# Respacing attention sets, long ScalarE operations and product order in an eight-core attention and ternary-FFN layer

## Chip, cores and metric

One Trainium2 chip, all eight cores, each with its own eighth of the tokens and no exchange between them. The metric is the device time in microseconds (us) of the slowest core, median over runs. Engines are named as in the profile: PE (TensorE matmul), PEld (its weight load), DVE (VectorE), ACT (ScalarE), POOL (GpSimd), SP (SyncE, here only a DMA queue).

## What is computed

The input has 2 x 8192 tokens of 2048 features; a core takes 2048 tokens. Per token the attention mixes the 16 heads of that one token (a 16 x 16 matrix), not the tokens. `_quantize` divides by the mean absolute weight, rounds and clips to -1, 0, 1.

```python
xn = _layernorm(x, axis=-1)
q, k, v = (xn @ W.T).reshape(B, S, 16, 128)        # for Wq, Wk, Wv
scores = einsum('bshd,bsgd->bshg', q, k) / sqrt(128)
s = einsum('bshg,bsgd->bshd', softmax(scores), v).reshape(B, S, 2048) @ Wo.T
hidden = sigmoid(xn @ Q(w1).T) * (xn @ Q(w2).T)    # h = 5632, Q = _quantize
g = silu(hidden @ Q(w3).T)
out = x + s * g
```

## The kernel before, in words

**Products and steps.** Every large matrix product is done by a two-by-two block scheme with seven products in place of eight. A *step* (an entry `n` of `subs`) makes one tile of four output blocks of 128 x 512 from seven products; a product (`product(n, pos)`, L712 to L788) is a run of 8 matmuls of 128x128 by 128x512 into one PSUM bank, 11 in the down projection. The left operands are seven blocks (four of the weights and three sums of them), the right ones seven as well. The tables `LBLK`, `RBLK`, `PBANK` (and `..._D` for the down projection) give for each position 0 to 6 which left block, which right block and which of banks 0 to 4.

**Slots.** One product is one *slot*, number 7n + pos. There are 180 steps, 1260 slots: steps 0 to 47 are q, k, v; 48 to 135 gate and up in turn (22 column groups, two steps each: `g`, `g`, `u`, `u`); 136 to 151 the output projection `o`; 152 to 179 the down projection `d`, in seven outer steps k of four (j = 0 to 3). A *unit* is the steps that share a left operand: two steps, 14 slots, in all that matters here. `Plan.fill` (L99 to L273) writes for every slot lists of further tasks for PE, DVE, ACT and POOL, and a time-sorted list for SP. Each engine walks its lists in order of slots and waits on semaphores, so whatever waits at the head of a queue holds all that is behind it. In a slot, DVE's `combine` and ACT's `snapshot` of this slot come ahead of the listed tasks, and PE's product too.

**Around a step.** ACT copies three results out of PSUM: `snapshot` (L1212 to L1227) of bank 0 after product 0 (`sn[0]`), of bank 2 after product 2 (3 in the down projection; `sn[2]`), and of bank 0 again after product 4 (`sn[1]`, the *third snapshot*, L1227). Product 4 and the next step's product 0 reuse bank 0 and wait for the snapshots before them. DVE's `combine` (L939 to L989) adds them: one operation in slot 1, three in slot 5 (L982, L984, L986), one in slot 6.

**Weights.** Each half of a unit's weights (1 MB, f32) is loaded by SP into one of two buffers `wf`. ACT casts it (`cast`, L1190; gate and up: scaled and rounded to integer, L1209, into `lbi`), in slots 1 and 3 of the unit before. DVE forms the sums (`left_sum`, L902 to L937): for gate and up first the clip of `lbi` (k = -1, L910), then four sums, in slots 4, 4, 6, 7, 9; for q, k, v, o four sums directly from `wf` in 3, 5, 7, 9, which keep both buffers until they end. The first product of the unit (position 0) waits for all of them. During gate and up, 44 pieces of w3 pass through the same two buffers twice: first to sum absolute values (`a3`, one every 4 slots, L1258), then to be quantized (`ec` on ACT, L1264; `el`, `eo`, `ei` on DVE; stored by POOL as `d_w3p`), 33 of them in gate and up and 11 in the output projection, there in slots 9 and 11 of a pair of steps.

**Attention.** It runs in the gaps of gate and up: 64 *sets* of four 128x128 problems, each a chain over the engines (L164 to L185): `S` on PE (mask and scores, L815, L819) in slot a, `mx` (DVE) a+1, `ex` (exponentials, ACT) a+2, `nm` (divide by the row sums, DVE, four operations, L1059) a+3, `T` on PE (transposes of v and of `eb`, L832, L835) a+5, `tv` (copy to `tt`, DVE, L1067) a+6, `AV` on PE (L845) a+7, `ao` (ACT) a+8. Set i starts in slot A0 + 9 i. Four sets share 128 tokens, whose k is loaded and gathered by POOL in two halves (`kl`, `kg`, L633); S of the next four waits for both. Beside it gate's tanh (`th`) and its affine step (`gt`, slot 9, L1296) run on ACT, `hv` on DVE, `he` on POOL.

**Down projection.** The seven right blocks lie in `rb`. Blocks 0 to 3 of an outer step are loaded (`rl`, 1.4 MB each, L520), blocks 4 to 6 are differences made by DVE (`en`, L1149, which also changes block 3), in slots 6 to 9 of the outer step's last group (j = 3). A buffer is reloaded when the products of that last group that read it are done: block 0 after product 1, block 1 after 2, block 3 after 4; block 2 has two buffers and comes early. For outer steps that complete an output quadrant, DVE (`ca`, `ml`), ACT (`si`), POOL (`pa`, `xa`) finish the result, x and s are loaded by SP and the output is stored by POOL.

Of the kernel before, what the change touches and what calls it, by code (L numbers as in the profile page):

```python
# [31 lines left out]
LBLK_D = (0, 1, 5, 2, 4, 6, 3)  # L32
RBLK_D = (0, 1, 6, 3, 5, 2, 4)
PBANK_D = (0, 1, 3, 2, 0, 2, 4)
# [10 lines left out]
SET_SLOTS = 9  # L45
# [3 lines left out]
class Plan:  # L49
# [49 lines left out]
    def fill(self):  # L99
# [14 lines left out]
        for z, ui, pc in prep_at:  # L114
# [49 lines left out]
        A0 = 7 * self.gv0 + 12  # L164
        for i in range(64):
            a = A0 + SET_SLOTS * i
# [3 lines left out]
            dve[a + 3].append(("nm", i))  # L170
            pe[a + 5].append(("T", i))
            dve[a + 6].append(("tv", i))
            pe[a + 7].append(("AV", i))
            act[a + 8].append(("ao", i))
            if i % 4 == 3:
                if i < 63:
# [4 lines left out]
                    pool[a + 6].append(("vl", i // 4 + 1))  # L181
                pool[a + 8].append(("aost", i // 4))
            elif i % 4 == 1 and i < 60:
                pool[a + 1].append(("kl", i // 4 + 1, 0))
        self.att_end = A0 + SET_SLOTS * 63 + 8  # L185
# [7 lines left out]
        i3 = (self.gam3_at - A0) // SET_SLOTS  # L193
        at = A0 + SET_SLOTS * i3 + 8
        self.gam3_set = i3 + 1
# [4 lines left out]
        for n, (kind, j, s, ui) in enumerate(self.subs):  # L200
            m = 7 * n
            if kind == "g":
# [4 lines left out]
                act[m + 9].append(("gt", n))  # L207
# [9 lines left out]
            elif kind == "d":  # L217
                late = 1 if s == 4 else 0
                end = 7 * self.nsub + 1
                for c, a in ((0, 2), (1, 6), (3, 6), (2, 7)):  # L220
                    if s in (2, 3, 4):
                        pool[m + a].append(("pa", n, c))
                    if s in QUAD:
                        dve[m + a + late].append(("ca", n, c))
                        act[m + a + late].append(("si", n, c))
                        dve[min(m + a + late + 1, end)].append(("ml", n, c))
                        pool[min(m + a + late + 1, end)].append(("xa", n, c))
# [53 lines left out]
def build_program():  # L281
# [155 lines left out]
    def right(k, q):  # L437
        return rb2[k % 2] if q == 2 else rb[q]
# [12 lines left out]
    def sync_program(e):  # L451
# [17 lines left out]
        for _, task in pl.sp:  # L469
# [33 lines left out]
            elif task[0] == "rl":  # L503
# [11 lines left out]
                else:  # L515
                    e.wait_ge(s_p, 7 * (pl.d0 + 4 * k - 1) + {0: 1, 1: 2, 3: 4}[q])
# [179 lines left out]
    def tensor_program(e):  # L696
# [15 lines left out]
        def product(n, pos):  # L712
# [3 lines left out]
            if pos == 0 and n > 0:  # L716
                e.wait_ge(s_snap, 3 * n)
            elif pos == 1 and n > 0:
                e.wait_ge(s_cc, 5 * n - 4)
            elif pos == 2 and n > 0:  # L720
                e.wait_ge(s_cc, 5 * n - 3 if kind == "d" else 5 * n - 2)
            elif pos == 3 and n > 0:
                e.wait_ge(s_cc, 5 * n - 2 if kind == "d" else 5 * n - 3)
            elif pos == 4:
                e.wait_ge(s_snap, 3 * n + 1)
            elif pos == 5:
                e.wait_ge(s_snap, 3 * n + 2)
            elif pos == 6 and n > 0:
                e.wait_ge(s_cc, 5 * n)
            if kind == "d":  # L730
# [15 lines left out]
                bank_no, nk = PBANK_D[pos], 11  # L746
            else:
# [5 lines left out]
                bank_no, nk = PBANK[pos], 8  # L753
# [21 lines left out]
            for i in range(nk):  # L775
                if kind == "d":
                    lt = left[:, i, LBLK_D[pos], :]
                    rt = right(s, RBLK_D[pos])[:, i, :]
# [72 lines left out]
    def vector_program(e):  # L851
# [87 lines left out]
        def combine(n, pos):  # L939
# [10 lines left out]
            if pos == 1:  # L950
# [23 lines left out]
                e.wait_ge(s_p, 7 * n + 2)  # L974
                e.wait_ge(s_snap, 3 * n + 1)
# [33 lines left out]
        for m in range(pl.nslot + 2):  # L1009
            if m < pl.nslot:  # L1010
                combine(m // 7, m % 7)
            for task in pl.dve[m]:
# [40 lines left out]
                elif what == "nm":  # L1053
# [4 lines left out]
                    for g in range(4):  # L1058
# [314 lines left out]
```

## Time and profile before

| | us |
|---|---|
| median of 3 runs (3028.06 to 3229.77) | 3034.32 |
| the profiled execution | 3033.51 |
| its span on the slowest core (cores: 2991.6 to 3032.0) | 3032.0 |
| PE busy | 2580.2 (85%) |
| DVE busy | 1758.1 (58%) |
| ACT busy | 1290.2 (43%) |
| POOL busy | 853.1 (28%) |
| mean granted TensorE clock | 0.937 |

The span runs from the first to the last instruction of core 1; the execution's own time is 1.5 us longer. A busy share counts time with an instruction in the engine; waits on semaphores are idle time. Matmuls overlap in PE, so the distance between starts, not the duration of one, says what a matmul costs.

### The profile page before, as it was taken

The page shows a single profiled execution, that of the slowest core. Times are in us where ns is not written, and L with a number is a line of the kernel's source. Part 1 is how long each engine was busy: PE and PEld are TensorE (multiplying, and loading weights), DVE is VectorE, ACT ScalarE, POOL GpSimd, SP SyncE. Part 2 cuts the span into 40 slices and gives each one's busy share as a digit, 9 for nine tenths or more (in the row PEclk, how much of TensorE's full clock was granted, in tenths as well). Part 3 has the DMA queues.
Part 4 walks back from the last instruction along what each step waited for, and adds up shares of the span by engine and source line. Part 5 has one row for each costly group of instructions (what it writes and reads, how often), then busy time and mean ns, then how long its engine had stood idle before and what let it go on. Part 6 is the DMA issues. An engine that isn't in the chain of part 4 may idle for free.

```text
span 3032.0 us, 39120 instructions; the slowest of 8 cores (2991.6 to 3032.0 us)
## 1 busy us (share of the span) xinstructions
PE 2580.2 (85%) x11888; PEld 1147.4 (38%) x11888; DVE 1758.1 (58%) x2589; ACT 1290.2 (43%) x1915; POOL 853.1 (28%) x776
## 2 busy tenths in 40 slices
PE   4668999999898898888988888888968799799777
PEld 1223444444344344433433333434423343343233
DVE  5764343444455545767778666767666536435666
ACT  4314555565566575544554444555422211011112
POOL 4320011111133323342333333322411102334534
PEclk7889999999999999999999998999989999899899
DMA  8438999997577666566665666666667557546785
GB/s 141 97 124 259 325 313 318 305 321 251 177 245 247 234 226 215 180 193 182 182 200 179 179 179 190 188 174 189 210 199 204 180 168 220 176 143 215 212 240 159
DMA packets 164508, 632.25 MB, mean 209 GB/s; under 512 B 15568, under 2 KB 71504, under 8 KB 117712
## 3 DMA queue, kind: packets, MB, share of 16 engines
q1 hardware_dynamic: 111248, 453.36, 46.5%
q0 software_dynamic: 53056, 176.38, 21.5%
q8 instruction: 101, 1.65, 0.2%
q14 instruction: 103, 0.84, 0.1%
HBM read 503.66 MB, written 134.41 MB: 210 GB/s over the span
## 4 chain that ended last, share of the span: by engine, by line
PE 39%; DMA 20%; DVE 16%; issue 14%; ACT 6%; POOL 3%; DVEq 1%; SPq 1%; ACTq 0%; POOLq 0%
PE bank L785 36%; DMA wf<-w 5%; DMA wf<-wk 4%; DMA rb<-d_h 3%; ACT lbi L1209 2%; DMA wf<-wq 2%; DMA wf<-wv 2%; DVE lb L937 1%; DVE lb L910 1%; DVE rb L1149 1%; POOL xx L687 1%; DVE lb L931 1%; DVE we L1096 1%; DVE we L1100 1%; DVE sn L982 1%
## 5 line engine op out<-in xcount | busy, mean ns | idle before, releaser
L785 PE MATMUL bank<-xr,lb 128*128 128x512 f16 x7616 | 1757.6, 391 | 101.5 <-DVE lb L937 56.2
L785 PEld LDWEIGHTS bank<-xr,lb 128*128 128x128 bf16 x7616 | 753.2, 100 | 1022.1 <-issue 222.1
L785 PE MATMUL bank<-rb,l 128*128 128x512 f16 x2024 | 468.5, 394 | 67.5 <-DVE rb L1149 31.8
L1217 ACT COPY sn<-bank 128x512 f32<-128x512 f32 x180 | 105.2, 584 | 524.3 <-PE bank L785 519.5
L785 PEld LDWEIGHTS bank<-rb,l 128*128 128x128 fp8e4 x2024 | 202.1, 101 | 332.1 <-issue 113.9
L982 DVE TENSOR_TENSOR sn<-sn,bank 128x512 f32<-128x512 f32 x180 | 123.2, 684 | 290.4 <-ACT sn L1227 289.6
L785 PE MATMUL bank<-aop,lb 128*128 128x512 bf16 x896 | 206.7, 393 | 53.5 <-ACT sn L1227 36.9
L1222 ACT COPY sn<-bank 128x512 f32<-128x512 f32 x180 | 105.1, 584 | 303.7 <-PE bank L785 303.7
L1209 ACT ACTIVATE lbi<-wf,sml 128x2048 int16<-128x2048 f32 x88 | 176.5, 2006 | 28.6 <-DMA wf<-w 28.6
L1227 ACT COPY sn<-bank 128x512 f32<-128x512 f32 x180 | 104.8, 582 | 181.5 <-PE bank L785 181.2
L687 POOL TENSOR_TENSOR xx<-xx,ys 128x512 f32<-128x512 f32 x64 | 109.6, 1712 | 237.4 <-DVE ys L1168 235.9
L1251 ACT ACTIVATE ab<-ab 128x2048 f32<-128x2048 f32 x88 | 168.3, 1913 | 0.0
L785 PEld LDWEIGHTS bank<-aop,lb 128*128 128x128 bf16 x896 | 89.1, 101 | 170.9 <-issue 75.7
L1301 ACT ACTIVATE ys<-ys 128x512 f32<-128x512 f32 x64 | 39.9, 630 | 250.8 <-DVE ys L1160 195.9
L910 DVE TENSOR_SCALAR lb<-lbi 128x4096 bf16<-128x4096 int16 x44 | 57.4, 1304 | 141.9 <-ACT lbi L1209 141.8
L600 POOL TENSOR_TENSOR hxa<-cbh 128x512 f16<-128x512 f16 x42 | 55.4, 1318 | 279.7 <-DVE cbh L1074 252.9
L1290 ACT ACTIVATE thb<-thb 128x512 f16<-128x512 f16 x176 | 109.8, 632 | 36.3 <-DVE thb L984 33.3
L928 DVE TENSOR_TENSOR lb<-wf,wf 128x1024 bf16<-128x1024 f32 x36 | 45.9, 1276 | 134.8 <-DMA wf<-wk 57.3
L1273 ACT ACTIVATE eb<-bank,sml 128x128 bf16<-128x128 f32 x256 | 90.3, 368 | 71.9 <-DVE sml L1052 71.9
L633 POOL COPY kg<-kraw 128x1024 bf16<-128x1024 bf16 x32 | 66.4, 2075 | 190.7 <-PE bank L819 139.5
L1264 ACT ACTIVATE wfi<-wf,sml 128x2048 int16<-128x2048 f32 x44 | 88.3, 2007 | 71.0 <-DMA wf<-w 70.9
L657 POOL DMA_DIRECT2D d_w3p<-we x44 | 27.1, 616 | 308.0 <-DVE we L1102 258.4
(124 smaller groups left out, 3010.5 us busy)
## 6 DMA issues: line engine op xcount, KB each, us to landing
wf<-w SPq DMA_DIRECT2D x176, 1024.0 KB, 6.2
ab<-w SPq DMA_DIRECT2D x88, 1024.0 KB, 12.7
rb<-d_h SPq DMA_DIRECT2D x25, 1408.0 KB, 13.6
d_w3p<-we POOLq DMA_DIRECT2D x44, 784.0 KB, 6.6
l<-d_w3p SPq DMA_DIRECT2D x28, 1232.0 KB, 8.1
wf<-wq SPq DMA_DIRECT2D x24, 1024.0 KB, 9.8
d_h<-cbh POOLq DMA_DIRECT2D x44, 512.0 KB, 4.6
wf<-wk SPq DMA_DIRECT2D x16, 1024.0 KB, 13.6
```

The lines of the kernel that those rows point to most:

```text
L687: e.tensor_tensor(out=xx[i % 6][:], in0=xx[i % 6][:], in1=ys[n % 2][:, c, :], op=Alu.add).then_inc(s_xa, 1)
L785: m_ = e.matmul(out=bank[bank_no][:], lhsT=lt, rhs=rt, start=(i == 0 and pos not in (4, 5)), stop=(i == nk - 1), skip_group_check=True)
L910: e.tensor_scalar(out=L[:, 0:4, :], in0=lbufi(pi)[:], scalar1=1.0, scalar2=-1.0, op0=Alu.min, op1=Alu.max).then_inc(s_pv, 1)
L982: e.tensor_tensor(out=sn[3][:], in0=sn[1][:], in1=bank[3][:], op=Alu.add).then_inc(s_cc, 1)
L1209: e.activation(out=lbufi(pi)[:, 2 * half:2 * half + 2, :], in_=src[:], func=Act.Copy, scale=inv[:, col:col + 1]).then_inc(s_cast, 1)
L1217: e.copy(out=sn[0][:], in_=bank[0][:]).then_inc(s_snap, 1)
L1222: e.copy(out=sn[2][:], in_=bank[2][:]).then_inc(s_snap, 1)
L1227: e.copy(out=sn[1][:], in_=bank[0][:]).then_inc(s_snap, 1)
L1251: e.activation(out=ab[k % NAB][:], in_=ab[k % NAB][:], func=Act.Abs, accum_out=gacc[:, k:k + 1]).then_inc(s_abd, 1)
L1264: e.activation(out=wfi[i % 2][:, 0:2048], in_=wf[i % 2][:].rearrange("p a b -> p (a b)"), func=Act.Copy, scale=inv[:, 2:3]).then_inc(s_ec, 1)
L1273: m_ = e.activation(out=eb[:, g, :], in_=bank[5][:, g * 128:(g + 1) * 128], func=Act.Exp, scale=ISQ, bias=nm2[:, g:g + 1], accum_out=rs[:, ...
L1290: e.activation(out=tc, in_=tc, func=Act.Tanh, scale=0.5).then_inc(s_th, 1)
```

## The change

1. Attention sets are spaced by a frame of 35 slots for four sets (offsets 0, 7, 16, 25; before 9 apart), and within a set `nm`, `T`, `tv`, `AV`, `ao` move to a+4, a+7, a+8, a+11, a+12 (before a+3, a+5, a+6, a+7, a+8). The first set starts in slot 16 of the stage and not 12. POOL's tasks `vl` and `aost` move along.
2. `nm` scales `eb` by one tensor_tensor with the four reciprocals broadcast, not by four tensor_scalar.
3. For gate, up and o weights the casts move to slots 4 and 5, the sums to 6, 7, 8, 9, 10 (gate, up) or 5, 6, 7, 8 (o); `gt` to slot 11; the `a3` operations to slots 0, 7, 12, 13, 20, 21, 26 of every 28; the quantizing of w3 to a frame of 35 slots (0, 12, 26), in the output projection to slots 11 and 13. q, k and v keep their slots.
4. In the down projection bank 1 is filled first and bank 0 second; in the last group (j = 3) the order of the products is different again, and blocks 1, 3, 0 are reloaded after products 1, 2, 3. Snapshots, combines and bank waits follow. `late` becomes 2 for k = 4, and `ml`, `xa` come two slots after `ca` and not one.

```diff
-LBLK_D = (0, 1, 5, 2, 4, 6, 3)
-RBLK_D = (0, 1, 6, 3, 5, 2, 4)
-PBANK_D = (0, 1, 3, 2, 0, 2, 4)
+LBLK_D = ((1, 0, 5, 2, 4, 6, 3), (1, 2, 0, 5, 4, 6, 3))
+RBLK_D = ((1, 0, 6, 3, 5, 2, 4), (1, 3, 0, 6, 5, 2, 4))
+PBANK_D = ((1, 0, 3, 2, 0, 2, 4), (1, 2, 0, 3, 0, 2, 4))
...
-SET_SLOTS = 9
+FRAME = (0, 7, 16, 25)
+FRAME_SLOTS = 35
...
-            a = (1, 2) if single else (1, 3)
+            a = (1, 2) if single else ((1, 3) if units[ui][0] in "qkv" else (4, 5))
...
-                b = (2, 3, 4, 5) if single else (3, 5, 7, 9)
+                b = (2, 3, 4, 5) if single else ((3, 5, 7, 9) if units[ui][0] in "qkv" else (5, 6, 7, 8))
...
-                b = (4, 4, 6, 7, 9)
+                b = (6, 7, 8, 9, 10)
...
-            at = z0 + 5 + 4 * k
+            at = z0 + 28 * (k // 7) + (0, 7, 12, 13, 20, 21, 26)[k % 7]
...
-        self.gam3_at = z0 + 4 * 44 + 3
-        e0 = self.gam3_at + 18
+        self.gam3_at = z0 + 28 * 6 + 10
+        e0 = z0 + 28 * 7
         for k in range(44):
-            at = e0 + 23 * k // 2 if k < NPRE else 7 * self.o0 + 14 * ((k - NPRE) // 2) + 9 + 2 * ((k - NPRE) % 2)
+            at = e0 + 35 * (k // 3) + (0, 12, 26)[k % 3]
+            if k >= NPRE:
+                at = 7 * self.o0 + 14 * ((k - NPRE) // 2) + 11 + 2 * ((k - NPRE) % 2)
...
-        A0 = 7 * self.gv0 + 12
-        for i in range(64):
-            a = A0 + SET_SLOTS * i
+        A0 = 7 * self.gv0 + 16
+        sets = [A0 + FRAME_SLOTS * (i // 4) + FRAME[i % 4] for i in range(64)]
+        for i, a in enumerate(sets):
...
-            dve[a + 3].append(("nm", i))
-            pe[a + 5].append(("T", i))
-            dve[a + 6].append(("tv", i))
-            pe[a + 7].append(("AV", i))
-            act[a + 8].append(("ao", i))
+            dve[a + 4].append(("nm", i))
+            pe[a + 7].append(("T", i))
+            dve[a + 8].append(("tv", i))
+            pe[a + 11].append(("AV", i))
+            act[a + 12].append(("ao", i))
...
-                act[m + 9].append(("gt", n))
+                act[m + 11].append(("gt", n))
...
-                late = 1 if s == 4 else 0
+                late = 2 if s == 4 else 0
...
-            sp.append((7 * n3 + 1, ("rl", k, 0)))
-            sp.append((7 * n3 + 2, ("rl", k, 1)))
-            sp.append((7 * n3 + 4, ("rl", k, 3)))
+            sp.append((7 * n3 + 1, ("rl", k, 1)))
+            sp.append((7 * n3 + 2, ("rl", k, 3)))
+            sp.append((7 * n3 + 3, ("rl", k, 0)))
...
-                    for g in range(4):
-                        m_ = e.tensor_scalar(out=eb[:, g, :], in0=eb[:, g, :], scalar1=rr[:, g:g + 1], scalar2=None,
-                                             op0=Alu.mult)
-                    m_.then_inc(s_nm, 1)
+                    e.tensor_tensor(out=eb[:], in0=eb[:], in1=rr[:].unsqueeze(2).broadcast_to([128, 4, 128]),
+                                    op=Alu.mult).then_inc(s_nm, 1)
...
-                        e.wait_ge(s_p, 7 * n3 + 3 if k else 7 * n3)
+                        e.wait_ge(s_p, 7 * n3 + 4 if k else 7 * n3)
...
+            kind, j, _, _ = subs[n]
+            first, second = ((2, 1) if j == 3 else (1, 3)) if kind == "d" else (0, 2)
```

## Rows read from the trace of the kernel before

**Rows 1.** Windows by stage: us, then busy us and count per engine, PEclk, DMA, GB/s
```profile
core 1: us, PE busy (x) PEld busy (x) DVE busy (x) ACT busy (x) POOL busy (x), PEclk, DMA share, GB/s
0.00:778.20 778.20, 648.53 (x2817) 279.72 (x2818) 384.21 (x430) 371.20 (x423) 133.16 (x138) 0.93 0.80 243
778.20:2181.40 1403.20, 1226.15 (x6021) 563.01 (x6019) 900.70 (x1644) 763.41 (x1270) 468.91 (x410) 0.95 0.65 198
2181.40:2441.40 260.00, 206.55 (x898) 89.06 (x897) 158.68 (x220) 68.71 (x73) 37.01 (x51) 0.92 0.68 209
2441.40:3016.70 575.30, 498.93 (x2157) 215.57 (x2155) 307.01 (x291) 85.05 (x146) 207.92 (x172) 0.93 0.64 193
...
```
**Rows 2.** Waits of PE, 778.2 to 2181.4 us: total us, times, longest us
```profile
PE bank L845 <- DVE tt L1067: 100.5, 38, 7.2
PE bank L835 <- DVE eb L1059: 55.7, 25, 6.5
PE bank L815 <- POOL kg L633: 10.3, 2, 5.9
...
```
**Rows 3.** Timeline of PE, 1566 to 1586 us: start, us, operation, count
```profile
1566.66 3.62 PE L785 MATMUL bank<-xr,lb 128*128 128x512 f16 x16
...
1570.83 8.80 PE L785 MATMUL bank<-xr,lb 128*128 128x512 f16 x40
...
1579.93 3.62 PE L785 MATMUL bank<-xr,lb 128*128 128x512 f16 x16
1585.16 0.38 PE L845 MATMUL bank<-tt 128*128 128x128 bf16 x4 [1.62 <-DVE tt L1067]
1585.38 3.62 PE L785 MATMUL bank<-xr,lb 128*128 128x512 f16 x16
```
**Rows 4.** Timeline of PE behind a longer wait (in brackets: idle before)
```profile
985.79 0.38 PE L845 MATMUL bank<-tt 128*128 128x128 bf16 x4 [2.04 <-DVE tt L1067]
986.01 5.30 PE L785 MATMUL bank<-xr,lb 128*128 128x512 f16 x16
```
**Rows 5.** Waits of DVE, 778.2 to 2181.4 us
```profile
DVE lb L910 <- ACT lbi L1209: 138.3, 36, 8.1
```
**Rows 6.** Groups of DVE: shapes, count, busy us, mean ns of one, idle before
```profile
L1059 DVE TENSOR_SCALAR eb<-eb,sml 128x128 bf16<-128x128 bf16 x256 | 65.3, 324 | 7.6 <-DVE sml L1056 0.9
L986 DVE TENSOR_TENSOR cbb<-sn,sn 128x512 bf16<-128x512 f32 x64 | 44.4, 694 | 0.0
```
**Rows 7.** Timeline of a pair of steps in the output projection
```profile
2222.55 5.13 PE L785 MATMUL bank<-aop,lb 128*128 128x512 bf16 x16 [6.79 <-ACT sn L1227]
...
2242.70 1.22 DVE L937 TENSOR_TENSOR lb<-wf,lb 128x1024 bf16<-128x1024 f32 x1
...
2244.30 1.72 SPq L475 DMA_DIRECT2D wf<-w  x2
...
2255.57 2.00 ACT L1264 ACTIVATE wfi<-wf,sml 128x2048 int16<-128x2048 f32 x1 [11.88 <-DMA wf<-w]
...
2258.40 5.96 PE L785 MATMUL bank<-aop,lb 128*128 128x512 bf16 x16 [8.48 <-ACT sn L1227]
```
**Rows 8.** PE's timeline and the chain of waits, change to outer step k=2
```profile
2596.03 7.53 PE L785 MATMUL bank<-rb,l 128*128 128x512 f16 x22 [9.85 <-DMA rb<-d_h]
2608.46 3.95 PE L785 MATMUL bank<-rb,l 128*128 128x512 f16 x11 [4.90 <-DVE rb L1149]
...
2580.12 24.94 DMA rb<-d_h
...
```
**Rows 9.** Waits of PE, down projection and first stage
```profile
PE bank L785 <- DVE rb L1149: 31.8, 14, 4.9
...
PE bank L785 <- DVE lb L937: 56.2, 9, 18.0
```
**Rows 10.** Windows: a stretch of the first stage, and the large stage's last 981 us
```profile
300.00:450.00 150.00, 141.70 (x653) 63.23 (x651) 62.41 (x80) 87.33 (x100) 16.80 (x24) 1.00 0.98 317
...
1200.00:2181.40 981.40, 852.56 (x4192) 392.00 (x4189) 686.37 (x1240) 489.03 (x833) 336.39 (x298) 0.94 0.63 184
```
**Rows 11.** DMA issues of the w1, w2, w3 weights: count, KB each, median us to landing
```profile
wf<-w SPq DMA_DIRECT2D x176, 1024.0 KB, 6.2
```

More of the change, by code:

```diff
@@ L180, in fill @@
                     pool[a + 4].append(("kg", i // 4 + 1, 1))
-                    pool[a + 6].append(("vl", i // 4 + 1))
-                pool[a + 8].append(("aost", i // 4))
+                    pool[a + 8].append(("vl", i // 4 + 1))
+                pool[a + 12].append(("aost", i // 4))
             elif i % 4 == 1 and i < 60:
                 pool[a + 1].append(("kl", i // 4 + 1, 0))
-        self.att_end = A0 + SET_SLOTS * 63 + 8
+        self.att_end = sets[63] + 12
         pool[7 * self.gv0].append(("kl", 0, 0))
@@ L191, in fill @@
         pool[7 * self.gv0 + 8].append(("kg", 0, 1))
-        i3 = (self.gam3_at - A0) // SET_SLOTS
-        at = A0 + SET_SLOTS * i3 + 8
-        self.gam3_set = i3 + 1
+        i3 = min(i for i in range(64) if sets[i] + 8 >= self.gam3_at)
+        at = sets[i3] + 8
+        self.gam3_set = i3
         dve[at].append(("gam", 1))
@@ L223, in fill @@
                     if s in QUAD:
[L224 to L227, printed above, removed]
+                        dve[min(m + a + late, end)].append(("ca", n, c))
+                        act[min(m + a + late, end)].append(("si", n, c))
+                        dve[min(m + a + late + 2, end)].append(("ml", n, c))
+                        pool[min(m + a + late + 2, end)].append(("xa", n, c))
         for k, z in ((2, 0), (3, 10)):
@@ L714, in product @@
             m = 7 * n + pos
-            if pos == 0 and n > 0:
-                e.wait_ge(s_snap, 3 * n)
-            elif pos == 1 and n > 0:
+            last_of_four = kind == "d" and j == 3
+            bank_no = PBANK_D[j == 3][pos] if kind == "d" else PBANK[pos]
+            if bank_no == 0 and pos < 4:
+                if n > 0:
+                    e.wait_ge(s_snap, 3 * n)
+            elif bank_no == 1 and n > 0:
                 e.wait_ge(s_cc, 5 * n - 4)
[L720 to L723, printed above, removed]
+            elif bank_no == 2 and pos < 4 and n > 0:
+                e.wait_ge(s_cc, 5 * n - 2)
+            elif bank_no == 3 and n > 0:
+                e.wait_ge(s_cc, 5 * n - 3)
             elif pos == 4:
-                e.wait_ge(s_snap, 3 * n + 1)
+                e.wait_ge(s_snap, 3 * n + (2 if last_of_four else 1))
             elif pos == 5:
-                e.wait_ge(s_snap, 3 * n + 2)
+                e.wait_ge(s_snap, 3 * n + (1 if last_of_four else 2))
             elif pos == 6 and n > 0:
@@ L776, in product @@
                 if kind == "d":
-                    lt = left[:, i, LBLK_D[pos], :]
-                    rt = right(s, RBLK_D[pos])[:, i, :]
+                    lt = left[:, i, LBLK_D[j == 3][pos], :]
+                    rt = right(s, RBLK_D[j == 3][pos])[:, i, :]
                 elif kind == "o":
@@ L949, in combine @@
             oc = [HSLOT[c] for c in range(4)] if kind in "gu" else range(4)
-            if pos == 1:
+            four = kind == "d" and j == 3
+            if pos == (2 if four else 1):
                 if n >= 2 and kind in "qkvo" and subs[n - 2][0] in "qkvo":
@@ L973, in combine @@
                         e.wait_ge(s_xa, ob_of[n - 2, 2] + 1)
-                e.wait_ge(s_p, 7 * n + 2)
-                e.wait_ge(s_snap, 3 * n + 1)
+                e.wait_ge(s_p, 7 * n + pos + 1)
+                e.wait_ge(s_snap, 3 * n + (2 if four else 1))
                 e.tensor_tensor(out=out[:, oc[0], :], in0=sn[0][:], in1=bank[1][:], op=Alu.add).then_inc(s_cc, 1)
@@ L1212, in snapshot @@
         def snapshot(n, pos):
-            if pos == 0:
+            kind, j, _, _ = subs[n]
+            first, second = ((2, 1) if j == 3 else (1, 3)) if kind == "d" else (0, 2)
+            if pos == first:
                 if n > 0:
                     e.wait_ge(s_cc, 5 * n - 4)
-                e.wait_ge(s_p, 7 * n + 1)
+                e.wait_ge(s_p, 7 * n + pos + 1)
                 e.copy(out=sn[0][:], in_=bank[0][:]).then_inc(s_snap, 1)
-            elif pos == (3 if subs[n][0] == "d" else 2):
+            elif pos == second:
                 if n > 0:
```

8 lines of the change are left out of this document (4 added, 4 removed).

## The prediction

> **What bounds the kernel now.** I read the stretches first: the span cut where the first matmul of the next stage starts. They show the matmul engine (PE) busy in 87% of the gate/up/attention stage (1226.15 of 1403.2 us), 79% of the output projection and 87% of the down projection [rows 1]. No other engine passes 64% there (VectorE, 900.70 of 1403.2), and the DMA share is 0.64 to 0.68. So PE sets the pace and what can be won is its idle time, 177.1, 53.5 and 76.4 us, plus what the clock loses.
>
> Next I read PE's waits of the large stage. The second half of an attention set causes nearly all of them: AV waits for the copy `tt` 100.5 us in 38 waits, the transposes wait for `eb` 55.7 us in 25 [rows 2]. Then the timeline of PE, which gives the floor. Sixteen, then 40 matmuls of products stand between start times that make one matmul 0.2158 us (9.10 - 0.47 for 40, below), so a slot (a product of 8) is 1.726 us. A set adds to its slots: S 4.17 - 3.45 = 0.72, T 9.10 - 8.63 = 0.47, AV 0.22, together 1.41 us [rows 3]. The stage has 616 slots and 64 sets: 1063 + 90 = 1153 us, and took 1403.2. The excess of 250 is 177 of idle and 73 of slow matmuls. The slow ones follow the stalls: behind a wait of 2.04 us sixteen matmuls take 5.30 us, against 3.62 elsewhere [rows 3, 4]; the matmuls run at the lower of the two clock levels, 1.2 instead of 2.4 GHz, for part of that. A stall therefore costs about 1 + 73/177 = 1.41 times its length.
>
> **The sets' steps farther apart.** Between T and AV lie two products now (a+6, a+7) and four afterwards (a+8 to a+11); T itself moves from a+5 to a+7. Each wait gets 3.45 us more room. The waits for `tt` average 2.6 us and the longest is 7.2; those for `eb` 2.2 and 6.5 [rows 2]. Only the ones over 3.45 us can survive by their own lateness: if a quarter of them averages 2 us beyond, 16 of 63 leave about 32 us. What is queued behind each step changes too. VectorE meets `mx` of set i+1 right behind `tv` of set i when sets are 7 slots apart, so a late T also delays the next set's exponentials; but T is issued on PE before S there, and four products follow. GpSimd's queue moves along: between the S of a frame's fourth set and the next frame's first lie ten slots (17.3 us) instead of nine, for a gather, a load and a second gather; PE's 10.3 us for `kg` in two waits [rows 2] shrink with it. The loads that SP issues for casts are asked for six slots ahead as before, and what holds them is the free buffer.
>
> **ScalarE's long operations behind the third snapshot.** The casts of gate, up and o weights move from slots 1 and 3 to 4 and 5 of the unit, the clamp `k=-1` from 4 to 6, the last sum from 9 to 10. Nothing is added; the long operations no longer stand in front of the snapshots of slots 2 and 4. VectorE now waits 138.3 us in 36 times for `lbi` [rows 5]: it reaches the clamp in slot 4 while the second cast is queued in slot 3 behind snapshots. That blocking delays `nm`, `tv` and the combines, hence is part of why `tt` is late. With clamp and cast as many slots apart but no snapshot between them, I take it to halve. The cover of the sums shrinks from 5 to 4 slots (6.9 us) before the next unit's first product; if it is gone, the fourth rival happens.
>
> **Four scalings become one.** Per set, four TENSOR_SCALAR cost 65.3/64 = 1.02 us on VectorE; the new one has no row of its own. The nearest row is a two-input TENSOR_TENSOR on 128x512 with f32 inputs, 0.69 us [rows 6]. From the rows it lies between half and the whole of the old cost; taking 0.69, VectorE saves 0.33 x 64 = 21 us of busy time, and PE gets 0.3 us earlier an `eb` it mostly no longer waits for: 0 to 5 us, counted as 0.
> The Trainium skill (VectorE: DVE Perf Modes, What auto-detection actually checks) speaks against this edit: a two-source operation is packed only if every tensor is 16-bit with step 1, while a single-source one can use both ports; here the second source is f32 and repeated. By that page's one element a cycle the operation would take some 0.69 us (estimate, with its fixed start), and not half: the same sum.
>
> **Sum of the large stage.** I leave 32 us of long waits, 5 for `kg` (10.3 now; S of set 0 moves 4 slots later), 13 for everything that a stage with less slack newly shows: 50 us idle, times 1.41 = 71. The stage ends at 1153 + 71, rounded up for the a3 stretch to 1233: **-170 us**. Bounds: waits gone entirely but 10 us, -235; only the half of them, -100.
>
> **The output projection.** Sixteen steps of 7 slots are 193.4 us and took 260.0. Within a pair of steps the last sum of the weights ends at 2243.92; only then are the two `wf` buffers free, the loads of `e` go out at 2244.30, and ScalarE, already at `ec` in slot 9, stands 11.88 us until 2255.57, with the third snapshot (slot 11) queued behind it; PE waits 8.48 us for it and the pair lasts 2258.40 - 2222.55 = 35.9 us, not 24.2 [rows 7]. Now sums stand in slots 5 to 8 (the last behind the combine of slot 8, so 9 x 1.726 + 0.7 + 1.2, near 17.4 us of the pair), `ec` in 11 and 13 behind that snapshot. Load 10.5 us, `ec` 2, the next cast's load 7, then cast and four sums 8: a ring of about 28.5 us. So six pairs still lose 4.3 each, 26 us, plus 7 at the start for VectorE's `ats`, plus 6 of clock: 232. **-28 us**, from -10 (the ring is really 32) to -45.
>
> **The down projection.** 28 steps of 77 matmuls: 465 us; it took 575.3. At the change to k=2, `rb` 0 comes first and PE waits 9.85 us for it, the last of three loads lands 24.94 us after its issue at 2580.12, then VectorE's `en` operations of 3.1 us chain into PE's waits (4.90, and more behind) [rows 8]. The new order frees `rb` 1, 3, 0 after products 1, 2, 3 instead of 0, 1, 3 after 1, 2, 4. The last issue is 2.4 us earlier, and `rb` 3, on which the `en` chain hangs, is second in the queue. But now `rb` 0, the third, is needed by product 1. Applied to k=2 with the same landings (2596, 2605, and the second put at 2600): product 0 waits the same 9.85, product 1 waits 6.7, product 2 starts at 2607.4 instead of 2608.46, and the two later `en` waits (some 4.4 us) go: 5 us won. Of six changes three are of this kind (15 us), three small ones (2 to 7 us idle each) lose their waits for `en` (31.8 us over all [rows 9]), 10 us, and the clock gives 5. The steps with k=4 get `late` 2 on VectorE, ScalarE and GpSimd: no operation more. In every step bank 0 is refilled by product 1 instead of 0, so the third snapshot has a slot more. The tail is unchanged but for 0.7 us. **-30 us**, from 0 (loads merely swap places) to -55.
>
> **Forecast.** The profiled execution took 3033.51 us (span 3032.0), 0.8 below the median of 3034.32, which I ignore. 3033.5 - 170 - 28 - 30 = **2806 us**. The first stage (778.2 us [rows 1]) stays: but for its last unit, its casts keep slots 1 and 3.
>
> **Rivals.**
> First, VectorE takes PE's place. In the stretch after the a3 operations [rows 10] it was busy 686.37 of 981.4 us, 0.70, and work comes in bursts (combine, clamp, four sums, `e` sums in slots 5 to 10). If 0.72 were the most that this order sustains, (686 - 14)/0.72 = 933, the stage would shrink by 48 there and some 27 before: 3033.5 - 75 - 58 = 2900. For it: the share is already high and the bursts stay. Against it: the mean lateness of 2.6 us is below the new room of 3.45 [rows 2].
> Second, the bunched a3 operations. At slots 18 to 21 of a frame of 28, ScalarE has cast, gate, cast, a3, a3 on two `wf` buffers whose refill lands 6.2 us after its issue [rows 11]. By hand the a3 of slot 20 ends 5 us late, and slots 25 and 26 lose 4.6 us together; 6.3 frames x 4.6 x 1.41 = 41: 2847. For it: the refill is real; against: old a3 waits on DMA were short.
> Third, density itself lowers the clock. If everything from 778.2 us on (2806 - 778 - 15 of tail = 2013 us) ran at 0.92, the lowest mean in rows 1, instead of the 0.98 that my 1.41 implies: 2013 x 0.065 = 131 more, 2937. Against it stands 300 to 450, where PE is busy 94% at a granted clock of 1.00 with all eight cores in the same stage [rows 10].
> The Trainium skill (TensorE: Matmul & The Clock Gate, the paragraph on the peak-current limiter) says that dense matmuls on three cores of a die bring 13/16 of the full clock; by that the same stretches would take a fifth more. The trace at 1.00 disagrees, which is why this rival gets little.
> Fourth, slower: the left operand comes too late. The gate/up stage has 44 unit boundaries; sums now end in slot 10 of 14. If VectorE runs more than 6.9 us behind there, PE's first product of the unit waits. In the first stage such waits were 56.2 us in 9 [rows 9], 6.2 each; x 1.41 = 8.8, at 40 boundaries 350: 3156. It decides from a mean lag above four slots. Against it: outside rows 2 the stage has only 177.1 - 166.5 = 10.6 us of idle for all its other waits together, those for `lb` among them.
>
> **How the numbers follow.** Forecast 0.66, VectorE 0.15, a3 bunches 0.12, clock 0.02, late operands 0.03, anything else near no change 0.02. The range must cover the stage bounds: downward 2806 - 56 (part of the 65, 17 and 25 that the bounds allow), upward to the first rival: 2750 to 2905. Faster by over 2% (below 2973, about what a measurement of this kernel can tell): 0.93; within 2%: 0.04; slower: 0.03.
>
> **What would show it.** Right: waits for `tt` and `eb` under 40 us together, VectorE's wait for `lbi` under 70, PE's share of the large stage above 0.94 at a clock of 0.98, the o waits under 30 us, no `ec` in front of a late third snapshot, in the down stage a new wait for `rb` at product 1. Wrong: waits for `lb` at unit boundaries, waits for `sn` in the first 176 slots of over 40 us, or a dense stage at a granted clock below 0.93.

## The result, and the profile after

| | before | after |
|---|---|---|
| median of 3 runs, us | 3034.32 | 2998.16 (2904.16 to 3033.08) |
| profiled execution, us | 3033.51 | 2904.16 |
| its span, us | 3032.0 (core 1) | 2902.6 (core 7) |
| ratio of undisturbed runs | | 0.959 [0.955, 0.963] |

The change makes the kernel 4% faster. Two of the three runs of after had one die at a lower clock (0.88 to 0.91, against 0.95 to 0.96 on the other), so the median says too little, and everything below goes by undisturbed runs. The forecast of 2806 us lies 98 us below the 2904.16 of the profiled execution. That one is still 0.8 us inside the range, which ended at 2905; the two others that the ratio rests on, 2905.56 and 2912.55 us, lie above it.

The windows of after, cut where those of before were [rows 1]:

```profile
core 7: us, PE busy (x) PEld busy (x) DVE busy (x) ACT busy (x) POOL busy (x), PEclk, DMA share, GB/s
0.00:780.50 780.50, 650.25 (x2818) 279.65 (x2819) 384.72 (x430) 371.74 (x423) 133.66 (x138) 0.93 0.80 242
780.50:2071.80 1291.30, 1189.47 (x6021) 557.19 (x6020) 910.66 (x1451) 761.56 (x1270) 466.44 (x407) 0.98 0.70 214
2071.80:2316.10 244.30, 205.22 (x898) 88.85 (x897) 158.59 (x220) 67.89 (x73) 38.43 (x54) 0.94 0.74 226
2316.10:2887.10 571.00, 490.90 (x2157) 213.25 (x2155) 317.70 (x291) 85.39 (x146) 208.56 (x172) 0.94 0.62 194
```

The stages change by +2.3, -111.9, -15.7 and -4.3 us (forecast 0, -170, -28, -30). In the large stage PE's idle time falls from 177.1 to 101.8 us (forecast 50). Its busy time falls by 36.7 with the same matmuls: fewer of them run slowly. PE's waits in that stage [rows 2]:

```profile
PE bank L841 <- DVE eb L1065: 41.8, 25, 5.0
PE bank L851 <- DVE tt L1072: 34.3, 10, 5.0
PE bank L791 <- ACT sn L1229: 15.4, 8, 3.2
PE bank L791 <- ACT sn L1224: 9.7, 7, 2.8
PE bank L821 <- POOL kg L636: 0.2, 1, 0.2
```

`tt` fell from 38 waits to 10, but these 10 average 3.4 us: they aren't the tail of an even lateness. Waits for `sn`, 25.1 us together, have grown: all waits before other than those for `tt`, `eb` and `kg` came to 10.6. Nothing waits for `lb`. The waits of DVE [rows 5] and of ACT, with those for a piece of w3 (`wfi`):

```profile
DVE sn L989 <- ACT sn L1234: 107.9, 45, 5.1
DVE lb L916 <- ACT lbi L1214: 56.7, 35, 5.1
DVE we L1090 <- ACT wfi L1271: 49.3, 17, 6.6
DVE we L1090 <- DMA d_w3p<-we: 17.1, 6, 5.8
```
```profile
ACT wfi L1271 <- DMA wf<-w: 49.8, 15, 6.6
ACT wf L1265 <- DMA wf<-w: 40.5, 19, 4.6
```

The waits for a piece were there before, but much smaller:

```profile
DVE we L1085 <- ACT wfi L1264: 28.1, 14, 4.3
```
```profile
ACT wfi L1264 <- DMA wf<-w: 10.6, 6, 3.5
```

The timeline around one of the ten `tt` waits tells what they are:

```profile
1308.49 3.90 ACT L1214 ACTIVATE lbi<-wf,sml 128x2048 int16<-128x2048 f32 x2
...
1310.57 2.22 SPq L478 DMA_DIRECT2D wf<-w  x2
...
1319.03 2.00 ACT L1271 ACTIVATE wfi<-wf,sml 128x2048 int16<-128x2048 f32 x1 [6.64 <-DMA wf<-w]
...
1321.20 0.69 DVE L1090 TENSOR_SCALAR we<-wfi 128x2048 bf16<-128x2048 int16 x1 [6.63 <-ACT wfi L1271]
...
1323.28 0.68 DVE L1072 COPY tt<-bank 128x1024 bf16<-128x1024 bf16 x1
...
1324.21 0.38 PE L851 MATMUL bank<-tt 128*128 128x128 bf16 x4 [4.75 <-DVE tt L1072]
```

Read it from the top. The two casts of a unit (slots 4 and 5) run back to back and use up both `wf` buffers. Only then can the next loads go out (1310.57). The `ec` stands in the slot of the second cast or two slots behind it, so ScalarE stands 6.64 us for the load, VectorE 6.63 for ScalarE, `tt` comes late, and PE waits 4.75. Such stalls come back at 1631.20 (4.11) and 1936.03 (4.33), and for `eb` at 1291.80 (5.00), 1599.83 (4.99) and 1905.27 (5.00): 305 to 308 us apart. The pieces lie in a frame of 35 slots, the casts in one of 14; the two repeat together after 70 slots, and with the 28 slots of a column group of gate and up after 140. The groups of PE's instructions from 1291.80 to 1599.83 count 1,120 product matmuls, 8 to a slot: exactly 140 slots. Within a unit the pieces fall on slots 0, 12, 12, 7, 5, 5: half lie 5 to 7 slots in, right behind the casts.

In the output projection PE waits for another snapshot than before, in the fifth product (position 4) of a pair and no longer in its first:

```profile
PE bank L791 <- ACT sn L1224: 26.3, 8, 8.6
PE bank L791 <- DVE cbb L991: 11.6, 4, 9.5
```

From one of these waits to the next, 2119.61 to 2154.61, a pair of steps takes 35.0 us [rows 7]; the next take 27.2, 32.1, 32.3 and 28.4:

```profile
2138.56 0.33 SPq L478 DMA_DIRECT2D wf<-w  x1
...
2139.10 0.85 SPq L523 DMA_DIRECT2D rb<-d_h  x1
...
2140.11 0.34 SPq L478 DMA_DIRECT2D wf<-w  x1
...
2144.97 2.00 ACT L1271 ACTIVATE wfi<-wf,sml 128x2048 int16<-128x2048 f32 x1 [8.66 <-DMA wf<-w]
...
2151.99 2.00 ACT L1271 ACTIVATE wfi<-wf,sml 128x2048 int16<-128x2048 f32 x1 [5.02 <-DMA wf<-w]
...
2153.90 0.56 ACT L1224 COPY sn<-bank 128x512 f32<-128x512 f32 x1
...
2154.61 1.87 PE L791 MATMUL bank<-aop,lb 128*128 128x512 bf16 x4 [8.62 <-ACT sn L1224]
```

`ec` in slot 13 holds no third snapshot, but the first one of the next pair (L1224). Its load lands 11.9 us after its issue, and a 1.4 MB `rb` block goes out between the two pieces.

In the down projection the loads of `rb` cost more (23.2 us before), the chain of `en` less [rows 9], and the waits for the snapshot of bank 2 (L1229) have grown, from 12.6 us in 3:

```profile
PE bank L791 <- DMA rb<-d_h: 37.0, 9, 10.6
PE bank L791 <- ACT sn L1229: 28.7, 11, 7.4
PE bank L791 <- DVE rb L1154: 11.7, 7, 2.6
```

The change to k=2 [rows 8] has four waits, of 16.0 us together:

```profile
2472.91 4.85 PE L791 MATMUL bank<-rb,l 128*128 128x512 f16 x11 [10.57 <-DMA rb<-d_h]
2479.73 7.28 PE L791 MATMUL bank<-rb,l 128*128 128x512 f16 x33 [1.96 <-DMA rb<-d_h]
2489.35 4.91 PE L791 MATMUL bank<-rb,l 128*128 128x512 f16 x22 [2.34 <-DVE rb L1154]
2495.41 4.91 PE L791 MATMUL bank<-rb,l 128*128 128x512 f16 x22 [1.15 <-DVE rb L1154]
```

All 11 waits for L1229 come in the outer steps that complete an output. Five are of 1.8 us, and this is one of them:

```profile
2414.72 4.15 DVE L1173 TENSOR_TENSOR ys<-ys,ss 128x512 f32<-128x512 f32 x3
...
2418.79 2.13 DVE L1165 TENSOR_TENSOR ys<-ys,accA 128x512 f32<-128x512 f32 x1
...
2421.02 0.63 ACT L1308 ACTIVATE ys<-ys 128x512 f32<-128x512 f32 x1 [7.00 <-DVE ys L1165]
...
2421.55 0.57 ACT L1229 COPY sn<-bank 128x512 f32<-128x512 f32 x1
...
2422.26 2.53 PE L791 MATMUL bank<-rb2b,l 128*128 128x512 f16 x11 [1.80 <-ACT sn L1229]
```

With `ml` two slots behind `ca`, three `ml` (4.15 us) run ahead of the next `ca` (L1165). The sigmoid `si` (L1308) waits 7.00 us for that `ca`, with the snapshot queued behind it.

### The profile page after: what moved, and what is told of

Read it like the earlier page. It is cut to its first block, busy times and chain, and to the rows that moved or that the text cites. A ratio compares the mean times of both kernels' runs of the same rounds, so it can differ in the third digit from the quotient of the medians.

```text
span 2902.6 us, 38928 instructions; the slowest of 8 cores (2870.1 to 2902.6 us)
## 1 busy us (share of the span) xinstructions
PE 2535.9 (87%) x11888; PEld 1138.9 (39%) x11888; DVE 1778.2 (61%) x2397; ACT 1288.4 (44%) x1915; POOL 853.2 (29%) x776
## 4 chain that ended last, share of the span: by engine, by line
PE 38%; DMA 23%; DVE 14%; issue 12%; ACT 8%; POOL 3%; SPq 1%; DVEq 1%; ACTq 0%; POOLq 0%
PE bank L791 36%; DMA wf<-w 7%; DMA wf<-wk 4%; DMA rb<-d_h 3%; DMA wf<-wv 3%; ACT lbi L1214 2%; DMA d_w3p<-we 2%; DMA xs<-x 2%; POOL xx L690 1%; DVE lb L943 1%; DMA wf<-wq 1%; DVE we L1101 1%; ACT wfi L1271 1%; DVE we L1105 1%; DVE lb L937 1%
## 5 line engine op out<-in xcount | busy, mean ns | idle before, releaser
L791 PE MATMUL bank<-xr,lb 128*128 128x512 f16 x7616 | 1728.6, 387 | 114.9 <-DVE lb L943 57.0
L791 PE MATMUL bank<-rb,l 128*128 128x512 f16 x2024 | 458.0, 388 | 66.0 <-DMA rb<-d_h 37.0
L1224 ACT COPY sn<-bank 128x512 f32<-128x512 f32 x180 | 105.3, 585 | 410.4 <-PE bank L791 410.0
L1229 ACT COPY sn<-bank 128x512 f32<-128x512 f32 x180 | 105.2, 584 | 199.1 <-PE bank L791 196.0
L1308 ACT ACTIVATE ys<-ys 128x512 f32<-128x512 f32 x64 | 39.5, 630 | 213.1 <-DVE ys L1165 158.7
L1090 DVE TENSOR_SCALAR we<-wfi 128x2048 bf16<-128x2048 int16 x44 | 37.2, 845 | 109.0 <-ACT wfi L1271 91.9
L983 DVE TENSOR_TENSOR cbb<-sn,bank 128x512 bf16<-128x512 f32 x64 | 43.9, 685 | 96.9 <-PE bank L791 89.9
```

The source lines that it names most:

```text
L791: m_ = e.matmul(out=bank[bank_no][:], lhsT=lt, rhs=rt, start=(i == 0 and pos not in (4, 5)), stop=(i == nk - 1), skip_group_check=True)
L1224: e.copy(out=sn[0][:], in_=bank[0][:]).then_inc(s_snap, 1)
L1229: e.copy(out=sn[2][:], in_=bank[2][:]).then_inc(s_snap, 1)
```

## The experiments

The edits are shown against the changed kernel, and `...` marks what is left out. Stage times come from each run's own profiled execution, on its slowest core; they scatter, the more so in d, where the eight cores of one execution lie 9 to 27 us apart. **S to o** is the distance from the first set's S to the first o product; for kernels whose first set starts in slot 12 instead of 16, four slots (6.9 us) are taken off. **o** runs to the first d product, with the wait ahead of it in brackets; **d** from its first to its last product.

| run | ratio [95%] | S to o | o | d |
|---|---|---|---|---|
| before | 1 | 1368 | 260 | 575 |
| after | 0.959 [0.955, 0.963] | 1262 | 244 | 571 |
| e1 | 0.968 [0.966, 0.970] | 1275 | 265 | 564 |
| e2 | none | 1388 | 247 | 579 |
| e3 | 0.948 [0.943, 0.953] | 1199 | 279 (14.5) | 562 |
| e4 | 0.964 [0.954, 0.974] | 1262 | 248 | 572 |
| e5 | 0.946 [0.941, 0.950] | 1204 | 281 (15) | 547 |
| e6 | 0.947 [0.944, 0.949] | 1209 | 275 (14) | 562 |
| e7 | 0.946 [0.943, 0.950] | 1205 | 277 (14) | 570 |
| e8 | 0.962 [0.959, 0.965] | 1255 | 266 (12) | 567 |
| e9 | 0.972 [0.968, 0.976] | 1288 | 272 (11) | 562 |
| e10 | 0.948 [0.946, 0.951] | 1244 | 242 | 561 |
| e12 | 0.962 [0.942, 0.981] | 1290 | 248 | 559 |

The means over the eight cores of the same executions check these figures. S to o: before 1361, after 1256, e1 1268, e2 1387, e3 1205, e8 1252, e9 1285, e10 1240, e12 1288. o: before 264.5, after 245.8, e3 273.3, e8 266.4, e10 244.7.

**e1: the spacing and the order of products alone.** Casts, sums, `gt`, `a3`, `ec`, `nm`, `late` and `ml` are as before.

```diff
-            a = (1, 2) if single else ((1, 3) if units[ui][0] in "qkv" else (4, 5))
+            a = (1, 2) if single else (1, 3)
...
-            at = e0 + 35 * (k // 3) + (0, 12, 26)[k % 3]
+            at = e0 + 23 * k // 2
```

> The changed kernel with the long ScalarE operations, the four scalings and late/ml as before: only the sets' spacing and the product order of the down projection are new. Theory A (the spacing alone takes most of the waits for tt and eb): gate/up/attention stage 1310 to 1340 us against 1403 before and 1291 after, waits for tt and eb together under 90 us. Theory B (the casts in front of the snapshots made tt late, spacing is secondary): stage above 1360 us. Output projection as before, about 260 us. Down projection: if the new order alone is worth what its waits say, about 560 us, below the 571 of after, because the ml operations stand one slot after ca.

S to o is 1275 us, 93 below before, and the whole large stage takes 1304.9, a little under the 1310 to 1340 expected. PE's waits in its large stage:

```profile
PE bank L841 <- DVE eb L1066: 37.8, 16, 5.0
PE bank L791 <- ACT sn L1236: 24.7, 10, 6.2
PE bank L791 <- DVE lb L916: 15.7, 8, 4.0
PE bank L851 <- DVE tt L1074: 11.2, 8, 2.3
```

The spacing alone brings most of the gain. With the casts in their old places the third snapshot (L1236) and `lb` become late; with them moved, other waits take their place, worth 13 us less.

**e2: the long operations alone,** with `late` 2 and `ml` two slots behind; sets, `nm` and order as before.

```diff
+        sets = [A0 + 9 * i for i in range(64)]
...
+            pe[a + 5].append(("T", i))
+            dve[a + 6].append(("tv", i))
+            pe[a + 7].append(("AV", i))
```

> The changed kernel with sets 9 slots apart, the four scalings and the old product order: only the long ScalarE operations' slots and late/ml of the down projection are new. Theory A: the large stage stays at 1370 to 1400 us, because AV still follows T after two products. Theory B: it falls below 1340 us. Output projection about 244 us as after, since nothing else touches it. Down projection slower than before: 575 plus 16 steps times about 1.8 us, some 590 us, if ml two slots after ca holds ScalarE's snapshot up; 575 if not.

There is no ratio for it; its lowest time is 3036.49 us, that of before beside it 3026.04. S to o is 20 us longer than before, and the large stage, with 1423.5 us, lies above both expectations: `eb` and `tt` cost PE 98.3 and 86.0 us. o is 13 shorter, as expected; d takes 579, near the lower of its two figures. Alone the new places cost time in the large stage; with the wider sets (after against e1) they gain 13, together with the new form of `nm`, which e4 shows to be worth nothing there.

**e12: the wider steps without the frame.** Sets 9 apart again, T and AV at a+7 and a+11.

```diff
-        sets = [A0 + FRAME_SLOTS * (i // 4) + FRAME[i % 4] for i in range(64)]
+        sets = [A0 + 9 * i for i in range(64)]
```

> The changed kernel with sets 9 slots apart (as before) instead of the frame of 35 with offsets 0, 7, 16, 25, but with the wider steps inside a set (nm, T, tv, AV, ao at a+4, 7, 8, 11, 12, first set in slot 16), and ml/xa one slot after ca. It separates the two halves of the respacing. If the room between T and AV (four products instead of two) is what brought the gain, the distance from the first S to the first o product stays near the changed kernel's 1261.7 us: 1250 to 1275. Rival: the gain came from the frame, which keeps the sets at fixed places of a pair of steps; then the measure goes to 1300 or more, most of the way back to the 1367.6 of before. In both cases the down projection takes some 562 us (ml one slot earlier), 9 less than the changed kernel.

1290 us lies between the two expectations (the ratio alone, with an interval up to 0.981, would leave open whether it is 2% faster). Against e2 the room within the set is worth 98 us, the frame another 28. With the missing frame go two kinds of waits for loads of attention operands, v and q, that after doesn't have:

```profile
PE bank L838 <- DMA blkv<-d_v: 12.0, 4, 5.9
PE bank L821 <- DMA blkq<-d_q: 10.5, 2, 6.6
```

A likely reading is that a set that holds its buffers longer leaves the next load less time, and that the ten slots between frames give it back. It was not tested by itself, nor that it is all of the 28.

**e3: `ec` away from the casts.** One piece per unit, always in slot 12; 30 of them in gate/up and 14 in o; `ml` and `xa` one slot behind `ca`.

```diff
-NPRE = 33
+NPRE = 30
...
-        e0 = z0 + 28 * 7
+        e0 = z0 + 28 * 7 - 16
...
-            at = e0 + 35 * (k // 3) + (0, 12, 26)[k % 3]
+            at = e0 + 14 * k + (3 if k == 0 else 0)
```

> The changed kernel with the quantizing of w3 in slot 12 of every pair of steps (14 apart, never within 6 slots behind the casts; 30 pieces in gate/up and 14 in the output projection) and with ml and xa one slot after ca. Theory C (what is left of the stalls comes from ec waiting on ScalarE for one of the two wf buffers, with VectorE's el behind it): ScalarE's waits for wf in 1200 us to the stage's end fall from 50 to under 10 us, waits for tt and eb from 76 to under 30, the large stage from 1291 to 1220 to 1240 us. Theory D (VectorE is simply full): its work is the same, so the stage stays above 1275 us. The output projection has three pieces more and pays 5 to 12 us. Down projection: 571 minus 16 to 25 us from ml.

S to o falls to 1199 us, 63 below after. Windows, then PE's waits in the large stage:

```profile
796.60:2024.90 1228.30, 1173.42 (x6019) 553.19 (x6018) 927.47 (x1424) 755.69 (x1267) 460.71 (x404) 0.99 0.73 221
2024.90:2303.00 278.10, 210.57 (x896) 89.25 (x893) 173.08 (x247) 73.79 (x76) 39.80 (x56) 0.90 0.75 219
```
```profile
PE bank L841 <- DVE eb L1065: 31.7, 24, 3.0
PE bank L791 <- ACT sn L1229: 17.8, 11, 4.1
PE bank L851 <- DVE tt L1072: 4.6, 5, 1.3
```

The waits for `tt` are gone but for 4.6 us, none for `eb` exceeds 3.0, and ScalarE doesn't wait for a piece (`wfi`) at all. The 14 pieces in o, where 5 to 12 us were expected, take back 35 us there (27.5 in the mean over the cores), 14.5 of them a wait of the first d product for w3 (`l`). d gains 9.5 us where 16 to 25 were expected.

**e8: the control.** 30 pieces, but in after's frame of 35.

```diff
-NPRE = 33
+NPRE = 30
```

> Control for e3: 30 pieces of w3 in gate/up as there, but in the changed kernel's frame of 35 slots (0, 12, 26), where half of them lie 5 to 7 slots into a pair, right behind the two casts. Time from the first S to the first product of the output projection: after 1261.7 us, e3 1198.6. Theory C (the collision with the casts on the two wf buffers): 1245 to 1262 us, since the places are those of after. Rival (three pieces less of work did it): 1200 to 1220 us.

1255: three pieces fewer are worth 6 us; the other 57 of e3 are their place (47 in the mean over the cores). The waits for `tt` that e3 had lost are back:

```profile
PE bank L851 <- DVE tt L1072: 33.0, 11, 6.6
```

**e9: every piece right behind the casts.** 30 pieces, all in slot 6 of a unit.

```diff
+        e0 = z0 + 188
...
+            at = e0 + 14 * k
```

> e3 with every one of the 30 pieces in slot 6 of its pair, one slot behind the second cast, in place of slot 12. Theory C: each piece now waits for the refill of its buffer, ScalarE's waits for wf at ec go from under 5 to over 100 us, and the time from the first S to the first product of the output projection rises from 1198.6 to 1280 us or more. Rival (only the uneven rhythm of 35 against 28 slots hurts, not the place): it stays within 15 us of e3.

S to o rises to 1288, 89 above e3 (80 in the mean over the cores): the pieces come as often, but each stands in slot 6 of a unit and not in slot 12 of the unit before. ACT's wait for the piece is less than the 100 us expected, but in 25 of 30 places:

```profile
ACT wfi L1271 <- DMA wf<-w: 80.6, 25, 5.7
```

**e10: 33 pieces at places by hand.** 27 lie in slots 10, 12 or 1 of a unit, three in slot 6 and three in slot 2. The latter six belong to three groups whose pieces are only 10 slots apart.

```diff
+EC = (183, 194, 206, 216, 226, 236, 250, 264, 278, 292, 304, 314, 324, 334, 348, 362, 376, 390,
+      402, 412, 422, 432, 446, 460, 474, 488, 502, 516, 530, 544, 558, 572, 586)
...
+                at = z0 + EC[k]
```

> All 33 pieces in gate/up, so that the output projection is that of the changed kernel, but placed by hand: 27 of them 10 to 14 slots into a pair, three at slot 6, three at slot 2; ml and xa one slot after ca. From the first S to the output projection 1205 to 1220 us (after 1261.7), output projection 244, down projection 562 us: whole span about 2845 us, ratio to before 0.935 to 0.942, faster than e3 and e7.

A miss: 1244 where at most 1220 was expected. ScalarE no longer waits much for pieces (8.1 us in 3), but VectorE does for the store of the piece before, since `we` is a single buffer:

```profile
DVE we L1092 <- DMA d_w3p<-we: 19.8, 4, 10.4
```

Unit by unit, in the mean over the cores, the 36 us above e3 all arise in and just behind these three groups. The wait for the store says that a piece also wants its distance from the last; how much of the 36 is that, and how much the three pieces in slot 6, the run doesn't separate. As o loses nothing here, the ratio equals that of e3.

**e4: old order of products and four-fold `nm`,** `ml` one slot behind.

```diff
-LBLK_D = ((1, 0, 5, 2, 4, 6, 3), (1, 2, 0, 5, 4, 6, 3))
+LBLK_D = (0, 1, 5, 2, 4, 6, 3)
...
+                    for g in range(4):
+                        m_ = e.tensor_scalar(out=eb[:, g, :], in0=eb[:, g, :], scalar1=rr[:, g:g + 1], scalar2=None,
+                                             op0=Alu.mult)
```

> The changed kernel with four scalings of 128x128 instead of one of 128x512, with the old product order in the down projection, and with ml and xa one slot after ca. If the one scaling matters for the stalls, the large stage is 8 us or more longer than 1291; if it is hidden, within 4 us. Down projection: if the order is worth what its waits say (5 to 10 us), it takes 560 to 570 us, and e1 less by that; if the order is worth nothing, e1 and this one are alike.

S to o is the same 1262: `nm` is worth nothing here. The down projection, at 572 just above the 560 to 570 expected, is 10 us longer than e3's, which differs there by the order alone.

**e5: e3 with the early casts and half the `rb` loads.**

```diff
+                nh = 11 if k == 0 or q == 2 else 5
+                e.dma_start(out=right(k, q)[:, 0:nh, :], in_=d_h[ROUT[k], b2, :, kh:kh + nh, :]).then_inc(s_rl[q], 16)
```

> e3 with the casts of gate, up and o back in slots 1 and 3, sums and gate step in their old slots (w3 quantized in slot 12 of every pair, a3 bunched as in e3). If the place behind the third snapshot is worth something once ec does not collide, the large stage is 20 us or more above e3's 1228; if only the collision of casts and ec counted, it is within 10 us of it. Down projection: blocks 0, 1 and 3 of every later outer step are loaded with 5 of their 11 parts only (the rest of the block is old data, so the output is not the layer's). Theory: PE's waits for rb are DMA time. Then waits for rb loads fall from 37 to under 8 us and the down projection from 562 to 535 to 545 us. Rival: they come from the en chain on VectorE and do not fall.

S to o is 1204: once the pieces are out of the way, the place of the casts is worth 5 us, no more than e3 and e7, equal in that stage, differ. With half the bytes (and so not the layer's output) the down projection drops 15 us: waits for `rb` loads fall from 36.8 to 9.3 us, but DVE's `en` rises from 11.9 to 24.9.

**e6: e3 with `a3` every four slots.**

```diff
-            at = z0 + 28 * (k // 7) + (0, 7, 12, 13, 20, 21, 26)[k % 7]
+            at = z0 + 5 + 4 * k
```

> e3 with the 44 a3 operations one every 4 slots, as before the change, in place of bunches of up to four long operations. Theory: bunches make ScalarE wait for wf (47 us) and PE for the snapshot of slot 2 (14 of 18 us, all in the first 400 us of the stage); with uniform places the stage falls by 10 to 20 us. Rival: uniform ones stand in front of snapshots and cost as much, within 8 us.

1209: not better than the bunches (1199 and 1205).

**e7: e3 with the first d steps waiting for 11 pieces of w3 each instead of all 44.**

```diff
+                if n < pl.d0 + 4:
+                    e.wait_ge(s_w3st, 16 * 11 * (m + 1))
```

> e3 with one wait less strict: the first loads of w3 pieces in the down projection wait for the 11 stored pieces that they read, not for all 44. In e3 PE stood 14.5 us at the start of the down projection for that load. The wait goes to 2 to 8 us (the load of block 1 still waits for all 44), the whole time falls by 6 to 12 us against e3: ratio to before about 0.945.

A miss: the wait for `l` stayed at 13.7 us. On SP's queue the loads of two `rb` blocks, which do wait for all 44 pieces, stand in front of it: they go out at 2271.77 us, the load of `l` at 2272.86.

## Why the prediction was right or wrong

**The bound and the direction were right.** PE set the pace, its idle time was what could be won, and the gain in the large stage came from the respacing (e1, -93 us), most of it from the room within a set (e2 against e12, 98).

**The price of a stall was right.** 1153 + 1.41 x 101.8 of idle = 1297 for after's stage (it took 1291.3); 1153 + 1.41 x 54.9 = 1230 for e3's (1228.3). In eleven of the twelve kernels measured here beside before the same sum comes within 7 us of the stage's time, in e2 within 11. So the floor and the factor held, and the miss is in the idle time. (The working takes 0.2158 us per matmul from 0.47 for T, and 0.47 from 0.2158. Stretches without sets bear it out: 112 matmuls between 2023.45 and 2047.62 us of after make 0.2158.)

**The step that failed: the idle time left, 32 us for long waits and "13 for everything that a stage with less slack newly shows".** 50 us were left with the 5 for `kg`, and 101.8 came: 76.1 (`eb` and `tt`) for the 32, 25.1 (`sn`) for the 13, 0.2 for the 5. The 32 took its long waits from the lateness of the old profile. What was missed is a collision that the change itself makes far worse: half the pieces of w3 stand right behind two casts that have just used both buffers. e8 against e3 prices it at 57 us, and e9 makes it larger by putting all pieces there. Without it, in e3, `eb` and `tt` cost 36.3 us. The prediction cleared SP's loads with "what holds them is the free buffer" and did not ask when that buffer comes free under the new slots; laying the offsets 0, 12, 26 of 35 over the casts' 14 would have shown it. Rid of the collision, the stage takes 1228.3 us, with three pieces fewer (6 us), and the forecast had 1233.

**The output projection: the ring of 28.5 us was mis-sized.** Its terms as listed (10.5, 2, 7, 8) add up to 27.5, and the pairs average 31.0. The 10.5 us for its load became 11.9 where an `rb` block goes out between the pieces, and `ec` in slot 13 was taken as harmless because it had left the third snapshot; it holds the first one of the next pair instead. -15.7 for -28; e2, with the old sets and order, has nearly the same, -13.

**The down projection: two terms failed.** The order of the products was priced at 25 us and a share of the clock; three pairs of runs that differ in this stage by it alone give 10.9 (before, e1), 10.4 (e4, e3) and 8.4 (e2, after) on the slowest core, and 5 to 7 in the mean over the eight cores. As named, the wait moved to product 1 and the `en` chain shrank (31.8 to 11.7 us), but loads took its place (23.2 to 37.0): the same bytes must come in the same gap, and e5 shows that halving them gains 15. And "no operation more" was counted as no cost for `ml` and `xa` two slots behind `ca`: after and e2, which have it, wait 11 and 14 times for that snapshot (28.7 and 30.4 us), the kernels with the new order and `ml` one slot behind 4 or 5 times (15.4 to 20.6; e4, with the old order, 6 times, 21.9). Eight of these with all loads take 559 to 570 us, median 562, against 571; in the means over the cores it is 558 against 567: some 9 us. A step moved without an added operation had pushed three of them in front of the one that ScalarE stood waiting for. `late` 2 alone gives 3 us (before and e4; e1 and e3), within the scatter.

**`nm`.** 65.3 us of VectorE became 47.8:

```profile
L1065 DVE TENSOR_TENSOR eb<-eb,sml 128x512 bf16<-128x512 bf16 x64 | 47.8, 746 | 7.0 <-DVE sml L1063 0.5
```

17.5 saved where 21 was estimated, and no time. The rule of the Trainium skill (VectorE: DVE Perf Modes, What auto-detection actually checks) that a two-source operation with an f32 source isn't packed agrees: 0.75 us each, near the 0.69 of the plain two-input operation.

**The rivals.** VectorE as the bound falls: from 1200 us to the stage's end e3 has VectorE busy 677.13 of 824.5 us, 0.82, above the 0.72 assumed as a ceiling. That its 2900 us lies nearest of all to the measured 2904 is luck. Bunched `a3` falls as a cause: the waits for `sn` L1229, 13.9 of their 15.4 us in the first 380, are the trace that it may have left, about half of the 29 us of idle assumed, and even spacing (e6) wins nothing. Density lowering the clock falls: the granted clock rose to 0.98, and to 0.99 in e3 with PE busy 95 to 96% on all eight cores, the upper level, 2.4 GHz. The Trainium skill (TensorE: Matmul & The Clock Gate, the paragraph on the peak-current limiter) would have 13/16 of the full clock there; the 0.98 and 0.99 of these stages don't agree. Late left operands fall for after (no wait for `lb`); e1 with the old places has 15.7 us of them in 8, so the danger was real for the other half of the change.

**The signs named beforehand.** Held: VectorE's wait for `lbi` under 70 (56.7), clock 0.98, no `ec` before a late third snapshot, a wait for `rb` at product 1. Missed: `tt` and `eb` under 40 (76.1), PE's share above 0.94 (0.92), o waits under 30 (38).

**Open:** what the remaining 31.7 us of waits for `eb` in e3 come from, how much of the frame's 28 us is the loads of v and q, how the 36 us of e10 divide, and the best kernel. e3, e6, e7 and e10 all end at 0.946 to 0.948, 1% below the changed kernel; none joins e3's S to o with e10's output projection.

## What to carry to other kernels

When work moves in a static schedule, lay each moved period over every other that shares its buffers, and ask for each meeting when the buffer comes free and what is queued behind the one who waits; the mean lateness from the old profile tells nothing of collisions that the new slots create. An operation that is neither added nor lengthened still costs when it moves ahead of one that another engine waits for. Where a queue's head is freed of one victim, name the next in line: here the first snapshot took the place of the third.

## What the hardware showed that was not expected

Thirty pieces of w3 (loads of 1 MB) moved from slot 12 of a unit to slot 6 of the next, eight slots or about 14 us, made 89 us (e9 against e3), some 3 us per piece, without a byte more. And denser work gave clock back: the same some 6,020 matmuls took 1226 us of busy time before, 1189 after, and 1173 in e3, at a mean granted clock of 0.95, 0.98 and 0.99.
